# Value products behind, instead of ahead of, the transposed score product of their slot

## The diff under test

In each slot that has value products, they are issued after the transposed score product of the slot. The waits inside the functions are the same.

```diff
                     score(j, n)
-                for j, m in values_at(slot):
-                    values(j, m)
                 j, m = at_slot(slot, AT_EXP)
                 if j:
                     score_T(j, m)
+                for j, m in values_at(slot):
+                    values(j, m)
                 if job_at(slot, AT_MAX):
                     turn_max(job_at(slot, AT_MAX))
```

## The program it belongs to

```python
scores = einsum('bhqd,bhkd->bhqk', q, k) * scale
scores = where(causal, scores, -inf)          # self-attention only
attn = softmax(scores, axis=-1)
ctx = einsum('bhqk,bhkd->bhqd', attn, v)
x = x + ctx_merged @ Wo + bo
```

## The kernel as it stood

| | before |
|---|---|
| median of 3 runs (range) | 908.23 us (905.05 to 910.11) |
| the profiled execution's own time | 914.64 us |
| its span | 912.8 us |
| mean granted TensorE clock | 0.901 |
| busy: TensorE matmuls | 708.6 us (78%) |
| busy: VectorE | 589.8 us (65%) |
| busy: ScalarE | 397.2 us (44%) |
| busy: GpSimd | 194.4 us (21%) |
| value products L769 | 121.3 us of TensorE |
| transposed score products L753 | 182.2 us of TensorE |
| score products L734 | 178.2 us of TensorE |

### Profiler output for the unedited kernel

One profiled execution on the slowest core, in us unless ns is written; L12 is line 12 of the kernel. 1 busy time (PEld: TensorE's weight loads), 2 busy tenths in 40 slices (PEclk: granted clock), 3 DMA queues, 4 the chain that ended last, 5 costly groups with the idle time before them and its releaser, 6 DMA issues. The chain is left out here.

```text
span 912.8 us, 12501 instructions
## 1 busy us (share of the span) xinstructions
PE 708.6 (78%) x4360; PEld 395.6 (43%) x4361; DVE 589.8 (65%) x1388; ACT 397.2 (44%) x784; POOL 194.4 (21%) x163
## 2 busy tenths in 40 slices
PE   0748788978989889879889888989784268988950
PEld 0424444634544433345334223423222268977940
DVE  6347566565477757467857766787724266788763
ACT  0202543545533656543455555366473034454430
POOL 7512112210102201013111102210214222232235
PEclk9859979989999989998799899799897589999995
DMA  9680900720660290084019206910000244363357
GB/s 272 207 154 2 207 3 1 170 41 1 121 106 1 58 152 1 5 166 92 13 39 157 32 1 134 238 69 1 24 24 0 96 165 170 112 243 147 129 208 228
DMA packets 63575, 91.05 MB, mean 100 GB/s; under 512 B 6881, under 2 KB 54369, under 8 KB 60961
## 3 DMA queue, kind: packets, MB, share of 16 engines
q1 hardware_dynamic: 59936, 85.88, 37.3%
q0 software_dynamic: 1536, 4.20, 1.4%
q10 hardware_dynamic: 2048, 0.27, 0.2%
HBM read 62.80 MB, written 27.26 MB: 99 GB/s over the span
## 5 line engine op out<-in xcount | busy, mean ns | idle before, releaser
L599 ACT ACTIVATE prob<-ps 128x512 f32<-128x512 f32 (+3 forms) x512 | 250.8, 519 | 253.6 <-PE ps L755 140.3
L1024 DVE TENSOR_REDUCE mx<-ps 128x1 f32<-128x512 f32 (+3 forms) x512 | 281.3, 584 | 93.8 <-PE ps L737 55.5
L734 PE MATMUL ps<-kst,qst 96*128 96x512 bf16 (+3 forms) x512 | 178.2, 363 | 38.4 <-DVE mx L1024 30.6
L753 PE MATMUL ps<-qst,kst 98*128 98x512 bf16 (+3 forms) x512 | 182.2, 360 | 29.8 <-ACT prob L599 18.3
L753 PEld LDWEIGHTS ps<-qst,kst 98*128 98x128 bf16 x512 | 50.6, 100 | 178.1 <-ACT prob L599 114.8
L769 PE MATMUL ps<-prob,v 128*32 128x512 f32 (+3 forms) x1024 | 121.3, 547 | 4.7 <-ACT pv_sb L666 3.5
L734 PEld LDWEIGHTS ps<-kst,qst 96*128 96x128 bf16 x512 | 52.7, 103 | 75.3 <-DVE mx L1024 46.1
L553 POOL TENSOR_TENSOR parts<-rem,parts 128x512 bf16<-128x512 f32 x32 | 37.0, 1156 | 222.8 <-ACT parts L619 222.8
L356 POOL TENSOR_TENSOR w_lo<-w_raw,w_hi 128x1024 fp32r<-128x1024 f32 x18 | 43.5, 2436 | 133.0 <-ACT w_hi L624 133.0
L684 ACT ACTIVATE h_all<-ps 128x256 f32<-128x256 f32 (+1 forms) x64 | 28.0, 437 | 76.0 <-PE ps L886 76.0
L538 POOL TENSOR_TENSOR xb<-xb,rows_sb 128x256 f32<-128x256 f32 x32 | 22.2, 724 | 173.8 <-DVE xn L983 173.8
(11 more groups left out here) (128 smaller groups left out, 1105.5 us busy)
## 6 DMA issues: line engine op xcount, KB each, us to landing
spill<-parts SPq DMA_DIRECT2D x32, 384.0 KB, 2.8
w_raw<-in_wi SPq DMA_DIRECT2D x10, 1024.0 KB, 5.9
w_raw<-in_wo_e SPq DMA_DIRECT2D x10, 1024.0 KB, 8.0
qst<-spill SPq DMA_DIRECT2D x16, 384.0 KB, 5.9
qst<-spill SPq DMA_DIRECT2D x48, 128.0 KB, 6.9
kst<-spill SPq DMA_DIRECT2D x16, 384.0 KB, 6.7
kst<-spill SPq DMA_DIRECT2D x48, 128.0 KB, 7.2
dsp<-disp SPq DMA_DIRECT2D x11, 512.0 KB, 6.4
```

The lines of the kernel that those rows point to most:

```text
L599: act.activation(prob[:, kt, h, q0:S], e_bank[n % N_E][:, q0:S], ACT.Exp, scale=SCALE).then_inc(e_done, 1)
L734: mm = pe.matmul(dst[:, o:o + w], qst[p][0:SROWS, h, qt * P:(qt + 1) * P], kst[p][0:SROWS, h, 0:w], start=True, stop=True)
L753: mm = pe.matmul(dst[:, q0:S], kst[p][0:XROWS, h, kt * P:(kt + 1) * P], qst[p][0:XROWS, h, q0:S], start=True, stop=True)
L1024: i = dve.tensor_reduce(mx[:, JOBS.index(j) % 2, hh, qt:qt + 1], s_bank[k % N_S][:, o:o + w], AX_X, ALU.max)
```

## Forecast, written ahead of the run

TensorE was taken as busiest but not alone, waiting 30.0 us for VectorE and 17.8 us for ScalarE. A cost of 3.5 us and a gain of about 2 us summed to +1.5 us: 909.5 us, range 902 to 917 us.

## Timing with the edit

New time over old: 1.0133, so slower.

The kernel after takes 920.98 us (median of 6 runs, 918.97 to 923.42) against 907.82 us before (6 runs, 903.85 to 910.11): ratio 1.0133, 95% interval 1.0097 to 1.017. That is slower by 13.2 us, above the forecast range of 902 to 917 us.

The account below looks back on a forecast made before the run.

Parts of the forecast that it names:

- The mechanism against the change: Behind ScalarE's copy, once per head group, the exchanged transposed product waits for an exponential; priced at 3.5 us in all.
- the term of 3.5 us: Cost behind ScalarE's copy: about a third of 10 us for 31 places, as TensorE waits for it at 4 only.
- The price of a place: Value block behind ScalarE's copy starts 0.55 us later, less the transposed product's own 0.22 us: 0.33 us.
- The symmetry in the other slots: Round the loop the exchange is nearly symmetric: most of the 17.8 us of transposed products' waits is moved, not removed.
- The gain of the other slots: ScalarE gets its exponential some 1.0 us earlier every fourth slot, freeing it sooner for copies VectorE awaits: about 2 us.
- The forecast's own strongest case for slower: ScalarE is behind at every one of the 31 places, each paying the full 0.33 us: about 918 us.

## Afterwards

### Why the prediction was wrong

**The main cause.** Once per job ScalarE copies the finished values out of their bank and then makes the next exponential. Two slots later the value block of the next job needs the copy, and the transposed score product needs that exponential, since it writes the bank that the exponential frees. Before the change TensorE issued the block first, and its 1.0 us covered the exponential. After it the transposed product stands first and waits for copy and exponential both, with the block held up behind it: 12.3 us of idle time before transposed products in that slot, at 26 of 31 places, where there was none. With all that hangs on it each place takes 0.52 us more on average, 16 us in all. With the exchange in that slot alone the kernel took 925.48 us (ratio 1.0181, interval 1.0086 to 1.0276); with the exchange in all the other slots alone 905.93 us (1.0001, 0.9956 to 1.0047), against 909.68 us for the kernel before beside them. With the full exchange and ScalarE's exponential put ahead of the copy it took 906.36 us (0.9987, 0.9946 to 1.0028).

**The mechanism against the change was named, and its weight was wrong.** The prediction priced this wait at 0.33 us a place, but counted a third of the 31 places, because TensorE's matmul rows showed a wait for the copy at 4 places only (3.5 us). That step failed: the term of 3.5 us measured 16 us (worked out below). How often the value block itself was seen waiting does not tell how often a product that needs a result some 0.5 us later would wait. And the matmul rows were the wrong ones to count by: a product's weight load stands ahead of it, and the weight loads of the value products in the kernel before waited for that copy at 26 places. The waits of TensorE's weight loads there, 60 to 700 us:

```profile
PEld ps L769 <- ACT pv_sb L666: 12.6, 26, 1.3
```

At 20 of the 26 the product ahead was still shown as running on the matmul row, so no idle time showed there. Of these 26 places 25 are among the 26 at which the transposed product waits in the kernel after.

**The price of a place was too small.** Take one such slot, the same in the profiles before and after. Before:

```profile
321.78 0.39 PE L753 MATMUL ps<-qst,kst 98*128 98x512 bf16 x1 [0.40 <-ACT prob L599]
...
322.32 1.07 PE L769 MATMUL ps<-prob,v 128*32 128x512 f32 x8
...
324.20 0.38 PE L753 MATMUL ps<-qst,kst 98*128 98x512 bf16 x1
```

After, with the exchanged product at 327.66:

```profile
326.68 0.39 PE L753 MATMUL ps<-qst,kst 98*128 98x512 bf16 x1
...
327.66 0.39 PE L753 MATMUL ps<-qst,kst 98*128 98x512 bf16 x1 [0.37 <-ACT prob L599]
...
327.98 1.06 PE L769 MATMUL ps<-prob,v 128*32 128x512 f32 x8
...
329.69 0.38 PE L753 MATMUL ps<-qst,kst 98*128 98x512 bf16 x1
```

The value block started 0.54 us behind the transposed product of the slot before (321.78 to 322.32), and after the change 1.30 us behind it (326.68 to 327.98): 0.76 us later, where 0.55 us was forecast. Of the 0.21 us more, the exchanged product has 0.11 us: it started 0.98 us behind the product of the slot before (327.66), and the forecast had put it at 322.65, 0.87 us behind. The other 0.10 us is the step from it to the block, 0.32 us in place of 0.22. From the block to the next transposed product it took 1.88 us before (322.32 to 324.20) and 1.71 us after (327.98 to 329.69), so 0.17 us came back, where 0.22 us was forecast. That makes 0.59 us in place of 0.33. Over all 31 places the mean time from the transposed product two ahead of the exchanged one to the one behind it went from 3.57 us before to 4.09 us after: 0.52 us, or 31 x 0.52 = 16 us, against the 3.5 us in the sum. It grew by more than 0.1 us at 27 of them.

**The symmetry in the other slots held.** The prediction said that the exchange elsewhere only moves the waits from one transposed product to the next; around the exchanged product it did. The mean time from the transposed product ahead of it to the one behind it was 3.27, 2.93 and 2.71 us in slots 5, 9 and 13 before, and 3.25, 2.94 and 2.79 us after; in slot 1 it went from 3.00 to 3.46 us. With the exchange in those 95 slots alone the time did not move beyond its interval.

**The gain of the other slots was put too low.** It was put at about 2 us, by ScalarE having its exponential earlier, as an eighth of 47.8 us of waits; an eighth of that is 6.0 us. Take TensorE's time from the first to the last transposed product, without the 31 stretches around slot 1 measured above. It was 479.8, 479.2 and 481.7 us in the three profiles with the exchange in the other slots, and 492.4, 490.6 and 490.2 us in the three without: some 11 us less. The time of the kernel shows at most a part of it: with these exchanges alone it took 905.93 us against 909.68 us, and the interval of its ratio, 0.9956 to 1.0047, holds no more than 4 us of gain. In two profiles some of it is lost again behind the attentions. These are the first products of the experts, in the profile before and in the one after:

```profile
732.42 0.57 PE L886 MATMUL ps<-x_hi,w_hi 128*128 128x256 f32 x1 [3.66 <-issue]
```

```profile
742.09 0.57 PE L886 MATMUL ps<-x_hi,w_hi 128*128 128x256 f32 x1 [9.53 <-issue]
```

TensorE stood idle 9.5 us there after the change, 8.8 us with the exchange in the other slots alone, and 3.7 us in the other four profiles; "issue" means that the profile shows nothing it waited for. A loss of 16 us, a gain of some 11 us and these 5.9 us come to 11 us, near the measured 13.2 us. For the exchange in the other slots alone the same sum, 11 us less 5.2 us, gives a gain of 6 us, more than its interval holds. The gain would also explain why the full exchange with the exponential ahead of the copy took 906.36 us though its places still cost 31 x (3.81 - 3.57) = 7 us more than before. These sums are argued from one profile of each kernel, not shown, and why that idle time grew stays open.

**The range was too narrow on the slow side.** The forecast's own strongest case for slower, every place paying 0.33 us, gave 918 us and lay outside the range of 902 to 917 us; it is near to what happened, at a higher price (a wait at 26 of 31 places, 0.52 us each on average). The clock does not explain the loss: the granted clock was 0.901 in the profile before and 0.905 in that of the slower kernel.

### What to carry to other kernels

Before two instructions are exchanged on one engine, look up what each waits for and in which order the other engine makes these two results: the order of issue on both should agree. Here the time was 907.82 us as it stood and 920.98 us turned round on TensorE alone; beside 909.68 us for the kernel as it stood it was 918.98 us (ratio 1.0079) turned round on ScalarE alone, and 906.36 us (0.9987) turned round on both. A wait that another instruction covers appears nowhere in the profile, so the price of taking that cover away is read from when the covered result is ready, not from the waits shown (0.52 us at each place here, on average). Count the places on TensorE's weight-load rows as well as on its matmul rows.

### What the runs showed of the hardware

The matmul rows understate a wait of TensorE. A transposed product of 512 columns is shown with 0.39 us, while products that do not wait follow each other at 0.22 us (326.68 and 326.90 in the profile after), so a part of each wait is hidden under the end of the product before. The exchanged product at 327.66 starts 0.76 us behind the product ahead of it (326.90), 0.54 us later than it would without a wait, and its row shows 0.37 us of idle time. The Trainium skill, Perfetto Trace Analysis, section Tensor Engine Instruction, says that the profiler estimates the end of a TensorE instruction; the overlap of these rows agrees. It also means that sums of such idle times give the sign and the places, and too small a price: 12.3 us here, where the places took 16 us more.

A wait of TensorE can also stand on the weight load alone. For the same copy of ScalarE the value products in the kernel before show 12.6 us at 26 places on the rows of their weight loads, and 3.5 us at 4 places on their matmul rows.
